# Gathered query rows prepared on VectorE, one maximum per query tile over two adjoining banks, and one bank for units and steps

**Profiler page.** One profiled execution on the slowest core, in us unless ns is written; L12 is line 12 of the kernel. 1 busy time (PEld: TensorE's weight loads), 2 busy tenths in 40 slices (PEclk: granted clock), 3 DMA queues, 4 the chain that ended last, 5 costly groups with the idle time before them and its releaser, 6 DMA issues.

```text
span 1269.4 us, 26142 instructions
## 1 busy us (share of the span) xinstructions
PE 890.1 (70%) x8716; PEld 423.0 (33%) x8716; DVE 834.8 (66%) x1955; ACT 531.5 (42%) x1085; POOL 494.0 (39%) x510
## 2 busy tenths in 40 slices
PE   2312667567746665554676889988988888899894
PEld 1110323223223322322333344434444444444342
DVE  4672598536974378643524776886778776688891
ACT  0100233123222232232342557666666566566674
POOL 3215367566774666656676412200150014100000
PEclk9999777777677676677766989999999999899997
DMA  3200102110211112112112311421122301322110
GB/s 117 92 1 2 46 20 81 48 49 17 81 47 31 34 31 80 33 31 65 33 34 101 87 35 43 138 90 52 51 101 86 120 19 52 134 68 69 36 41 29
DMA packets 56755, 73.73 MB, mean 58 GB/s; under 512 B 15409, under 2 KB 30272, under 8 KB 56640
## 3 DMA queue, kind: packets, MB, share of 16 engines
q1 hardware_dynamic: 48448, 71.25, 16.8%
q0 software_dynamic: 8192, 1.03, 1.6%
HBM read 29.81 MB, written 29.25 MB: 47 GB/s over the span
## 4 chain that ended last, share of the span: by engine, by line
PE 35%; POOL 24%; issue 14%; DVE 11%; DMA 7%; ACT 4%; SPq 3%; POOLq 0%; DVEq 0%; ACTq 0%
PE vbank L1398 10%; PE sbank L1386 9%; POOL q_sel L752 8%; PE mbank L1368 7%; POOL attention L789 7%; DVE mx_halves L1118 3%; PE ybank L1310 3%; DMA q_sel<-q_tokens,idx_gather 3%; DMA queries<-g_row 2%; PE xbank L1411 1%; PE ybank L1447 1%; DVE stats L1158 1%; ACT probs L848 1%; DMA queries<-q_parts 1%; PE ybank L1476 1%
## 5 line engine op out<-in xcount | busy, mean ns | idle before, releaser
L1118 DVE TENSOR_REDUCE mx_halves<-mbank 128x1 f32<-128x512 f32 (+1 forms) x768 | 492.2, 684 | 201.6 <-PE mbank L1368 187.1
L848 ACT ACTIVATE probs<-sbank 128x512 f32<-128x512 f32 (+1 forms) x768 | 406.8, 566 | 342.9 <-PE sbank L1386 337.4
L1386 PE MATMUL sbank<-queries,keys 128*128 128x512 bf16 (+1 forms) x768 | 274.3, 407 | 50.6 <-ACT probs L848 25.2
L1398 PE MATMUL vbank<-probs,values 128*32 128x128 f32 (+1 forms) x6144 | 286.1, 293 | 0.4 <-ACT pv_sb L860 0.2
L1368 PE MATMUL mbank<-keys,queries 128*128 128x512 bf16 (+1 forms) x768 | 267.9, 431 | 21.8 <-DVE mx_halves L1118 19.8
L1398 PEld LDWEIGHTS vbank<-probs,values 128*32 128x32 f32 x6144 | 143.9, 115 | 189.7 <-issue 142.4
L789 POOL DMA_INDIRECT attention<-o_sel,idx_scatter x128 | 150.1, 1173 | 82.2 <-issue 46.1
L752 POOL DMA_INDIRECT q_sel<-q_tokens,idx_gather x128 | 146.1, 1141 | 86.0 <-issue 51.4
L794 POOL TENSOR_TENSOR var<-mv,eps_t 128x8 f32<-128x8 f32 x12 | 2.4, 201 | 421.2 <-DVE mv L1162 421.2
L1368 PEld LDWEIGHTS mbank<-keys,queries 128*128 128x128 bf16 (+1 forms) x768 | 82.9, 119 | 117.6 <-DVE mx_halves L1118 45.2
L1386 PEld LDWEIGHTS sbank<-queries,keys 128*128 128x128 bf16 x768 | 69.2, 105 | 140.3 <-issue 66.8
(11 more groups left out here) (159 smaller groups left out, 859.4 us busy)
## 6 DMA issues: line engine op xcount, KB each, us to landing
k_parts<-k_part SPq DMA_DIRECT2D x48, 256.0 KB, 2.7
keys<-k_parts SPq DMA_DIRECT2D x64, 192.0 KB, 2.6
values<-v_all SPq DMA_DIRECT2D x32, 256.0 KB, 3.0
q_parts<-q_part SPq DMA_DIRECT2D x24, 256.0 KB, 2.6
queries<-q_parts SPq DMA_DIRECT2D x32, 192.0 KB, 3.3
values<-v_all SPq DMA_DIRECT2D x32, 128.0 KB, 2.6
xT<-in_xT SPq DMA_DIRECT2D x4, 512.0 KB, 3.7
attention<-x SPq DMA_DIRECT2D x4, 512.0 KB, 3.8
```

The lines of the kernel that those rows point to most:

```text
L848: act.activation(probs[:, kt % RING, 0:L.nq], sbank[kt % 2][:, 0:L.nq], ACT.Exp, scale=L.scale).then_inc(exp_done, 1)
L1118: dve.tensor_reduce(to, mbank[(2 * q + c) % M_BANKS][0:L.qw, :], AX_X, ALU.max).then_inc(max_red, 1)
L1386: pe.matmul(sbank[kt % 2][:, 0:L.nq], keys[:, s, kt * P:kt * P + P], queries[:, s, q0:q0 + L.nq], start=True, stop=True).then_inc(score_mm, 1)
L1398: ins = pe.matmul(vbank[VW * g:VW * g + VW, 0:w], values[:, s, c:c + VW], probs[:, kt % RING, g * w:g * w + w], start=(kt == 0), stop=(kt ...
```

**Starting point.**

| what | before |
|---|---|
| median of 3 runs | 1278.35 us |
| the profiled execution | 1271.53 us, span 1269.4 us |
| TensorE matmul / VectorE / ScalarE / GpSimd busy | 890.1 / 834.8 / 531.5 / 494.0 us |
| mean granted TensorE clock | 0.844 of full speed |
| chain that ended last | PE 35%, POOL 24%, issue 14%, DVE 11%, DMA 7% |
| the chain's POOL lines | gather L752 8%, scatter L789 7% |
| scatter L789, 128 DMAs | mean 1173 ns |
| the four operations of slot rows (L765, L767, L769, L772) | mean 388, 290, 373, 328 ns |
| low rows L738; the four of a split (L712 to L718) | mean 3644; 2358, 2133, 2354, 2129 ns |

**Reference program.**

```python
# layer 1: H = 16, hd = 8, top_u = 1024 // 5 = 204
query_norms = jnp.linalg.norm(Q, axis=2)
_, top_idx = jax.lax.top_k(query_norms, top_u)
Q_sel = jnp.take_along_axis(Q, top_idx[:, :, None], axis=1)
scores = jnp.einsum('bud,bld->bul', Q_sel, K) * scale
out_sel = jnp.einsum('bul,bld->bud', jax.nn.softmax(scores, axis=-1), V)
out_full = zeros.at[jnp.arange(BH)[:, None], top_idx].set(out_sel)
x = _layernorm(x + out_full_as_tokens @ Wo.T + bo)
# layer 2: h = 8, d // h = 16, four segments of 256 tokens that use 128, 64, 32 and 16 features
attn = jax.nn.softmax(jnp.einsum('bhqd,bhkd->bhqk', q, k) * d ** (-0.5), axis=-1)
attn_out = jnp.einsum('bhqk,bhkd->bhqd', attn, v)
x = _layernorm(x + project(attn_out) + x)
```

**Modification.** GpSimd keeps the indirect DMAs, which now go into a ring of four buffers; slot rows move to VectorE, k is split by two ScalarE casts and two VectorE subtractions, and the low rows go to VectorE. Splits between the layers stay on GpSimd. The maxima get two pairs of adjoining banks: one reduction of 1024 columns for each query tile in both layers replaces two of 512, and the small reduction over halves goes. To make room, `xbank` and `ybank` become one bank, so a unit's turn waits for the last step to be read and a step for the last turn. The gather's turn in TensorE's list moves from key tile 1 to key tile 2. The diff, with bookkeeping, unchanged bodies and the deleted GpSimd bodies cut:

```diff
@@ -87,10 +87,10 @@
 
 
 PREPARE = ([(1, "q", 0), (1, "q", 1), (2, "squares", 0), (2, "norm", 0), (3, "norm", 1), (3, "upper", 0)]
-           + [(5, "k", 0), (6, "k", 1)]
+           + [(5, "k", 0), (6, "k", 1), (7, "k_cast", 0), (8, "k_rest", 0), (9, "k_cast", 1), (10, "k_rest", 1)]
            + [(4 + r, "round", r) for r in range(ROUNDS)]
-           + [(15, "positions", 0), (16, "positions", 1), (17, "positions", 2), (17, "positions", 3)]
-           + [(17, "v", 0), (18, "v", 1), (18, "position", 0), (19, "digits", 0), (20, "index", 0), (22, "table", 0)])
+           + [(15, "positions", 0), (15, "positions", 1), (16, "positions", 2), (16, "positions", 3)]
+           + [(17, "v", 0), (18, "v", 1), (17, "position", 0), (18, "digits", 0), (19, "index", 0), (21, "table", 0)])
 
 PREPARE_FIRST = [({"v": 6}.get(step, slot), step, i) for slot, step, i in PREPARE]
 
@@ -299,7 +299,7 @@
         rest = sb("rest", [P, T])
         k_part = [sb(f"k_part{i}", [P, T], BF16) for i in range(3)]
         q_part = [sb(f"q_part{i}", [P, T], BF16) for i in range(3)]
-        q_sel = sb("q_sel", [HALF, 2, QTS, HD1])
+        q_sel = sb("q_sel", [HALF, RING, QTS, HD1])
         q_rest = sb("q_rest", [HALF, QTS, HD1])
         q_slots = sb("q_slots", [HALF, 2, (QTS - 1) * BLOCK + 48], BF16)
@@ -333,8 +333,7 @@
         queries = sb("queries", [KP, RING, T], BF16)
         values = sb("values", [P, RING, TT * 2 * VW])
         probs = sb("probs", [P, RING, 512])
-        mx2 = sb("mx_halves", [P, 2, QTS, 2])
-        mx = sb("mx", [P, QTS])
+        mx = sb("mx", [P, 2, QTS])
         g_part = sb("g_part", [P, 2, GUARD, QTS], BF16)
         g_row = sb("g_row", [GUARD * QTS, RING, P], BF16)
         pv_sb = sb("pv_sb", [P, 2, P])
@@ -342,11 +341,10 @@
         o_sel = sb("o_sel", [HALF, 2, QTS, HD1])
 
 
-        mbank = [ps(f"mbank{i}", [P, 512]) for i in range(M_BANKS)]
+        mbank = [ps(f"mbank{i}", [P, 1024]) for i in range(M_PAIRS)]
         sbank = [ps(f"sbank{i}", [P, 512]) for i in range(2)]
         vbank = ps("vbank", [P, 512])
-        xbank = ps("xbank", [P, 512])
-        ybank = ps("ybank", [P, 512])
+        xbank = ybank = ps("xbank", [P, 512])
         xbank_b, ybank_b = xbank[:, :].bitcast(BF16), ybank[:, :].bitcast(BF16)
...
-            def split_k(seg):
-                pool.wait_ge(y_read, seg.y("k", 1) + 1)
...
-
-            def low_rows(seg):
-
...
             def gather_rows(seg, u):
 
                 _, b, v = seg.unit(u)
+                if u >= RING or seg.units:
+                    pool.wait_ge(qs_rdy, b * 8 + (v - RING + 1))
...
-
-            def slot_rows(seg, u):
...
+                    pool.indirect_dma_start(q_sel[:, v % RING, i, :], None, token_rows(q1_dram), at).then_inc(rows_in[v % RING], 16)
 
             def scatter_indices(seg):
 
@@ -800,26 +766,22 @@
 
             def body(seg):
                 if seg.name == "first":
-                    split_k(seg)
-                    low_rows(seg)
-                    pool.wait_ge(c_wide, 4)
-                    for u in range(3):
+                    for u in range(2):
                         gather_rows(seg, u)
-                        slot_rows(seg, u)
+                    gather_rows(seg, 2)
                     pool.wait_ge(zero_out, 16 * B)
                 elif seg.layer is L1:
-                    scatter_indices(seg)
                     for u in range(L1.units):
-                        if seg.prepare and u == 2:
-                            split_k(seg)
-                        if seg.prepare and u == 5:
-                            low_rows(seg)
+                        turn_first = seg.prepare and u == 5
+                        if turn_first:
+                            scatter_rows(seg, u - 1)
                         if seg.layer_of(u + 3) is L1:
                             gather_rows(seg, u + 3)
-                            slot_rows(seg, u + 3)
+                        if u == 0:
+                            scatter_indices(seg)
                         if seg.between and u in (1, 2):
                             deviations(norm_no(seg, u - 1))
-                        if u:
+                        if u and not turn_first:
                             scatter_rows(seg, u - 1)
                         if seg.between and u == 4:
                             split_q2(seg)
@@ -877,6 +839,10 @@
                     normalise(norm_no(seg, 1), x1, xh, xh_rdy)
                 if name == "norm5":
                     normalise(norm_no(seg, 2), fin_in, y_sb, y_rdy)
+                if name == "k_cast":
+                    if i == 1:
+                        act.wait_ge(kr_rdy, seg.other + 1)
+                    act.activation(k_part[i][:, :], (rest if i else k32)[:, :], ACT.Copy).then_inc(kc_rdy, 1)
                 if name == "upper":
 
                     act.wait_ge(y_read, seg.y("norm", 1) + 1)
@@ -942,7 +908,7 @@
                         exps(seg, u, kt)
                         if kt == 1 and u:
                             copy_values(seg, u - 1)
-                        if kt == 1 and ("gather", u + AHEAD) in seg.index:
+                        if kt == 2 and ("gather", u + AHEAD) in seg.index:
                             copy_queries(seg, u + AHEAD)
                         for j, at in enumerate(seg.slot_kt):
                             if kt == at:
@@ -1082,11 +1048,14 @@
                     return (dig[:, i, :].rearrange("p (x o) -> p x o", o=1).broadcast_to(shape),
                             iota_x[:, 0:n].rearrange("p (o l) -> p o l", o=1).broadcast_to(shape), ALU.is_equal)
 
-                dve.tensor_tensor(lo1[:, :, :], *one_hot(1, LO)).then_inc(lo_rdy, 1)
-                dve.wait_ge(lo_rdy, seg.other + 1)
-                dve.tensor_scalar(lo_row[:, :, 0].rearrange("p t h l -> p t (h l)"),
-                                  lo1[:, :, :].rearrange("p (t h) l -> p t (h l)", t=TT), row_p[:, 0:1], None, ALU.mult)
-                dve.tensor_tensor(hi1[:, :, :], *one_hot(0, HI)).then_inc(hi_rdy, 1)
+                own(seg, dve.tensor_tensor(lo1[:, :, :], *one_hot(1, LO)))
+                ones = lo1[:, :, :].rearrange("p (t h) l -> p t h l", t=TT)
+                dve.tensor_scalar(lo_row[:, :, 0].rearrange("p t h l -> p t (h l)"), ones.rearrange("p t h l -> p t (h l)"),
+                                  row_p[:, 0:1], None, ALU.mult)
+                dve.tensor_tensor(lo_row[:, :, 1], ones,
+                                  iota_x[:, :].rearrange("p (t h o) -> p t h o", t=TT, o=1).broadcast_to([P, TT, H1, LO]),
+                                  ALU.mult)
+                dve.tensor_tensor(hi1[:, :, :], *one_hot(0, HI)).then_inc(dig_rdy, 1)
 
             def indices(seg):
 
@@ -1103,27 +1072,47 @@
                 dve.wait_ge(y_mm, seg.y("table", 0) + 1)
                 if seg.layer is not None:
                     dve.wait_ge(idxs_rdy, seg.batch + 1)
-                    for i in range(2):
-                        dve.wait_ge(rows_in[i], gathered(seg.batch, 6 + i))
+                    for i in range(RING):
+                        dve.wait_ge(rows_in[i], gathered(seg.batch, RING + i))
                 own(seg, dve.tensor_copy(idx_f[:, :, :].rearrange("p c h -> p (c h)"), ybank[0:HALF, 0:2 * H1]))
                 dve.tensor_copy(idx_g[:, :, :], idx_f[:, :, :]).then_inc(y_read, 1)
                 dve.wait_ge(y_read, seg.y("table", 0) + 1)
 
+            def slot_rows(seg, u):
+
+                _, b, v = seg.unit(u)
+                slot_read(dve, seg, u)
+                dve.wait_ge(rows_in[v % RING], gathered(b, v))
+                to = q_slots[:, v % 2, :]
+                block = bass.AP(to.tensor, to.offset, [list(to.ap[0]), [BLOCK, QTS], [SLOTS, HD1], [1, SLOTS]])
+                frm = q_sel[:, v % RING].rearrange("p i (d o) -> p i d o", o=1)
+                rest_q = q_rest[:, :, :].rearrange("p i (d o) -> p i d o", o=1)
+                own(seg, dve.tensor_copy(block[:, :, :, 0:3], frm.broadcast_to([HALF, QTS, HD1, 3])))
+                own(seg, dve.tensor_tensor(rest_q, frm, block[:, :, :, 0:1], ALU.subtract))
+                own(seg, dve.tensor_copy(block[:, :, :, 3:5], rest_q.broadcast_to([HALF, QTS, HD1, 2])))
+                dve.tensor_tensor(block[:, :, :, 5:6], rest_q, block[:, :, :, 3:4], ALU.subtract).then_inc(qs_rdy, 1)
+
+            def k_rest(seg, i):
+
+                dve.wait_ge(kc_rdy, seg.other * 2 + (i + 1))
+                if i == 0:
+                    dve.wait_ge(y_read, seg.y("k", 1) + 1)
+                    dve.tensor_tensor(rest[:, :], k32[:, :], k_part[0][:, :], ALU.subtract).then_inc(kr_rdy, 1)
+                else:
+                    dve.tensor_tensor(k_part[2][:, :], rest[:, :], k_part[1][:, :], ALU.subtract).then_inc(kp_rdy, 1)
+
             def maximum(seg, u, q):
 
                 L, b, v = seg.unit(u)
-                for c in range(2):
-                    to = mx2[0:L.qw, v % 2, q, c:c + 1]
```

(83 more changed lines are left out.)

18 lines of the change are left out of this document (removed).

**Predicted.** VectorE's list, with about 100 us of work, was to become the bound of a first-layer batch, at about 126 us. The terms: 1278 - 72 - 20 - 5 - 5 = 1176 us, with 1130 to 1218 us in 8 of 10 cases.

**After the run.** Run time went up by 2.6%.

The changed kernel takes 1313.86 us (median of 4 runs, 1307.93 to 1316.45) against 1279.22 us for the kernel before on the same chip: a ratio of 1.0261, 95% interval 1.0224 to 1.0298. It is 2.6% slower. The profiled execution after has a span of 1311.2 us, against 1269.4 us.

The account below looks back on a forecast made before the run.

Parts of the forecast that it names:

- the batches of layer 1: First layer, middle batches: about 126 us each instead of 150.5, 3 × 24 = 72 us saved.
- layer 2: Second layer, where TensorE is busy for 499 of 565 us: a net 5 us saved.
- the wait of the steps: Layer 2, shared bank: some 25 odd steps wait for VectorE's reading of a turn, up to 1 us each.
- VectorE relief: Layer 2: VectorE has about 0.4 us less work a unit, mostly off the path.
- Its list then has about 100 us of work and becomes the bound: First layer, middle batch: VectorE's list becomes the bound, through the search rounds above all; about 126 us a batch.
- slot rows ahead of TensorE's gather turn: First layer batches: a new wait between VectorE and TensorE, named beside the round trips without a size of its own.
- a granted clock of 0.70: First layer, middle batch before the change: TensorE busy for 94.8 of 150.5 us at this clock; no change in it priced.
- GpSimd's landings and the long wait for the index product: First layer, per batch: eight landings (13.5 us) removed from GpSimd; VectorE's 10.8 us wait for the index product mostly goes.
- The last batch of layer 1: End of the first layer, few steps: five units shrink by about 4 us each, 20 us saved.
- The maxima: VectorE's reductions in a first-layer batch: 1.22 us replaces 2 × 0.684, about 5 us less work over 32.
- the first preparation: The first preparation saves about 5 us.
- The strongest way to slower: Shared bank and slot rows cause mutual waits: first layer saves nothing, layer 2 loses 0.4 us a unit, 1305 us; slower 0.05.

**Why the prediction was wrong.**

The kernel was forecast at 1176 us, 103 us faster; it came out at 1313.9 us, 35 us slower. Two steps of the forecast failed: the batches of layer 1, priced at 24 us saved each, cost 12 each (107 us of the error), and layer 2, priced at 5 us saved, lost 25.6 (31 us).

**The main cause of the slowdown is the new bank layout, and in it the single bank for units and steps.** With everything else of the change kept, but separate banks for units and steps and three single maxima banks, the kernel took 1278.8 us (ratio 0.9988, 0.9964 to 1.0013), so the layout costs 35 us, the whole of the loss. Put alone into the kernel before, the shared bank made 1308.4 us of 1280.1; with the pairs of maxima banks added it was 1294.3. Layer 2 shows how: between the output turns of the last units of the two layers (TensorE transposes a unit's outputs there) it went from 531.2 to 556.8 us, and came back to 530.9 with separate banks. Of these 25.6 us, 20.5 are time in which TensorE isn't busy. Its next step has to wait until VectorE has read the last output turn (20.9 us in 22 waits that the kernel before doesn't have). Another 9.4 us in 8 waits of output turns for the guard copy (VectorE takes a unit's guard rows out of the shared bank) came with the pairs: they are missing with the shared bank alone, and there with the pairs added. Against them TensorE's wait for a maxima bank fell from 11.6 to 1.0 us.

The forecast had seen the wait of the steps and priced it fairly, "some 25 odd steps" at "up to 1 us each". What failed is the term set against it: a VectorE relief worth a little more than that, which gave 5 us saved for layer 2, though the same sentence called the relief "mostly off the path". The relief is real in busy time, from 406.4 to 384.8 us. What it shows in TensorE's waits is 10.6 us less for a maxima bank, and the new waits for the guard copy took 9.4 of them back. In units without steps it was worth nothing: three at the end took 19.18 us before and 19.14 after.

**The larger error is in layer 1, and it hid the gain that should have covered the bank.** The step was "Its list then has about 100 us of work and becomes the bound", about 126 us a batch. The amount was right: VectorE was busy for 99.4 us in the middle batch. But the batch took 163.6 us. It was priced as VectorE's list plus 26 us. Before, the batch was 50 us longer than GpSimd's list, and after, 64 us longer than VectorE's: no engine was the bound, since lists in order wait for each other. On GpSimd the slot rows ran beside VectorE's search rounds; on VectorE they stand behind a round, a k subtraction or the positions, and TensorE, with all later scores and values behind the gather's turn (its transposition of the slot rows), stands until VectorE comes to 1 us of work: 11.74 us in the worst unit, 32.7 us in the batch. Then VectorE waits up to 1.89 us a unit for TensorE. The forecast named "slot rows ahead of TensorE's gather turn" and gave it no number. These numbers price it:
- With separate banks and only the slot rows put back on GpSimd, the kernel took 1238.8 us instead of 1278.8, and a middle batch 138.7 us instead of 157.1.
- With separate banks and the slot rows left on VectorE but ahead of the unit's first step, it took 1247.4 us instead of 1278.8. In the changed kernel with its shared bank the same reordering gave 1289.2 instead of 1313.9. VectorE's work is the same in both orders, so the place in the list costs 25 to 31 us.

So taking the k split and the low rows off GpSimd was worth about 42 us (1238.8 against 1281.3 in the same runs, where the deeper gather ring, the changed order of steps and the later gather's turn came along). The moved slot rows gave that back.

**A term that the forecast didn't have is TensorE's own time.** It read a granted clock of 0.70 in layer 1 and let it stand. Of the 13.3 us that the middle batch grew, 7.0 are TensorE's: the same 773 matmuls took 101.6 us at 0.67 instead of 94.6 at 0.70. In the batch behind it they are 9.4 of 11.9 us. With separate banks the middle batch had 92.8 us at 0.72, and waits no shorter than beside the shared bank. So what the layout costs in layer 1 shows as a slower TensorE and not as longer waits. Each figure is from one execution, and what sets the clock there stays open.

**What came as forecast.** GpSimd's landings and the long wait for the index product went (13.5 and 10.8 us a batch to 2.8 and 2.7). The last batch of layer 1, with few steps on VectorE, shrank from 142.0 to 119.5 us, 22.5 us where 20 were forecast. There the same slot rows on VectorE pay: put back on GpSimd, that batch took 141.8 us instead of 116.4. The maxima were priced right too, 1223 ns where another reduction of 1024 columns had shown 1220; and beside a shared bank the pairs didn't hurt (1294.3 us with them, 1308.4 without). Not so the first preparation: put at 5 us saved, it took 2.9 us longer.

**The rival.** The strongest way to slower, 1305 us (its own terms add up to 1304), had "the shared bank and slot rows behind the rounds" make the engines "wait for each other in turn", with nothing saved in layer 1 and 0.4 us lost in each of 64 units. Layer 1 lost 12.2 us (34.7 less 22.5), and layer 2 25.6 us, 0.40 a unit. All ways to slower together were given 5 chances in 100, though the profile before already had this one's sign: TensorE waited 26.8 us a batch for slot rows at that very turn. The question to put to that wait was what will stand ahead of the slot rows in their new list.

The Trainium skill's page "PSUM — Partial Sum Buffer", section "Engine vs sequencer instructions", says that ScalarE's and VectorE's queues are strictly first in, first out, and that matmuls start in program order. The traces agree: in the 11.74 us at the gather's turn TensorE started none of the matmuls behind it.

**What stays open.** The order with slot rows first on VectorE is still 8.7 us behind that with slot rows on GpSimd. How much of this is the 8.5 us of work a batch (4 operations of 226 to 305 ns, 8 units) and how much the steps of the unit before, still ahead of them, wasn't separated. Beside GpSimd's old work the bank layout costs 14 us, beside the moved work 35; why the two together cost 21 us more than each alone wasn't traced, and the single bank without the pairs wasn't run beside the moved work. The two changes of order that one bank needs (the guard copy behind a step, the gather's turn one key tile later) are not part of the 35 us, since the kernel with separate banks kept them and had layer 2 at 530.9 us. The 28 us of the shared bank alone do hold what they cost or give in layer 1: TensorE's wait for GpSimd's slot rows was 16.7 us there against 26.8.

**What to carry to other kernels.**

Before moving work to another engine, look in its list for what will stand ahead of it, and in the consumer's list for what will stand behind it: 1 us of work behind some 10 us of other steps let TensorE stand for 11.7 us, though both engines had over a third of the batch free. Put work that another engine waits for ahead of long work of one's own, and leave it on an engine that comes to it in time where that can't be done. Two users of one PSUM bank become one chain through every engine that reads it; count relief on another engine against that only where a wait for this engine shows what it would take away. And where the granted clock is below full speed, price TensorE's own time as a range too: here the same matmuls of a middle batch took 92.8 to 105.3 us.

**What the runs showed of the hardware.**

GpSimd's large element-wise operations held up small ones of VectorE. Timeline of the kernel before, GpSimd and VectorE:
```profile
318.83 2.36 POOL L712 TENSOR_TENSOR k_part<-k,ones_t 128x1024 bf16<-128x1024 f32 x1
320.43 0.81 DVE L1127 TENSOR_SCALAR g_part<-mx 102x4 bf16<-102x4 f32 x1
321.27 2.14 POOL L714 TENSOR_TENSOR rest<-k,k_part 128x1024 f32<-128x1024 f32 x1
321.56 1.87 DVE L1045 TENSOR_TENSOR found<-found 128x1 int32<-128x1 int32 x1
```
The small `g_part` (102 x 4), which took 0.17 us at 382.04 of the kernel after, took 0.81 here and ended with the GpSimd operation at 321.2; `found` (128 x 1) took 1.87 us and ended at 323.4 with the next one. Over the whole kernel this `found` averaged 413 ns before and 159 ns after, with the k split off GpSimd (44 times, 11 us less). The Trainium skill's page "SBUF — State Buffer", section "Who interferes with whom", describes this as an exclusive lock: one of the two blocks until the other has finished its instruction. The ends of these pairs, within 0.1 us of each other, agree. This was not in the forecast. It is part of what taking the k split off GpSimd gave VectorE; how much of it reached the kernel's time no run parts.

TensorE ran slower behind a stall. Windows of the kernel after in layer 2. Near the end of the first, TensorE stood for 2.75 us, for exponentials that ScalarE hadn't written yet; at 1107.5 follows a wait of 0.79 us for the shared bank:
```profile
1100.00:1104.00 4.00, 1.39 (x21) 0.61 (x19) 1.34 (x2) 4.00 (x11) 3.31 (x2) 1.00 0.01 2
1104.00:1110.00 6.00, 4.98 (x25) 2.20 (x25) 1.63 (x3) 1.76 (x4) 5.64 (x3) 0.56 0.01 2
1110.00:1116.00 6.00, 6.00 (x43) 2.12 (x42) 2.34 (x4) 2.93 (x6) 0.00 (x0) 0.59 0.00 0
1116.00:1122.00 6.00, 5.97 (x68) 2.88 (x66) 4.21 (x7) 3.93 (x8) 4.23 (x2) 1.00 0.32 91
```
In the first window TensorE was busy for 1.39 of 4 us at a granted clock of 1.00 (2.4 GHz); in the two behind it the clock was 0.56 and 0.59, near the lower level (1.2 GHz), and a pair of score matmuls took 1.04 us in the timeline instead of 0.60. At 1116 the clock was back at 1.00. No run parts what this adds to the waits themselves, and over a batch it doesn't simply follow them: with separate banks and the slot rows ahead of the step TensorE stood for 51.2 us of a middle batch at a mean clock of 0.66, and with them behind the step for 64.3 us at 0.72.
